# Map step of the hyperbolic attention: constants as immediates, a VectorE reciprocal, and five calls reordered on three engines

## The diff under test

Three VectorE operations of the map (L683, L689, L690) take their constant as an immediate of tensor_scalar, where they read it as a broadcast second tensor. The inverse of the norm comes from a VectorE reciprocal and not from a third exponential on ScalarE. On VectorE the series is called ahead of the normalisation of L2, and the first half of the src values ahead of that of T1. On ScalarE the map's exponentials come behind the exponentials of L3 and T2, and the exponential of T0 ahead of the arccosh of L2. On GpSimd the shift of T0 comes ahead of the mask of L1.

```diff
--- before.py
+++ after.py
@@ -279,8 +279,6 @@
     mapped = sb("mapped", [P, GT, 2, C])
     m_mink, m_norm, m_ep, m_en, m_cosh2, m_s, m_p, m_x, m_log, m_sinh2, m_rn, m_small = (
         sb(f"map_{n}", [P, n_h]) for n in ("mink", "norm", "ep", "en", "cosh2", "s", "p", "x", "log", "sinh2", "rn", "small"))
-    norm_floor = sb("norm_floor", [P, 1])
-    to_all = lambda ap: ap[:, 0:1].broadcast_to([P, n_h])
     row_max = {s: sb(f"row_max_{s}", [P, ring[s], H]) for s in ring}
     room = [TOKENS + 2 * GATES * C]
 
@@ -337,7 +335,6 @@
             def _(dve):
                 nc.vector.memset(eps5[:, :], 1e-5)
                 nc.vector.memset(eps6[:, :], 1e-6)
-                nc.vector.memset(norm_floor[:, :], 1e-8)
                 nc.vector.memset(m.zero_row[:, :], 0.0)
                 nc.vector.memset(one[:, :], 1.0)
                 for k in V:
@@ -680,14 +677,14 @@
         dve.wait_ge(S["map_v"], 1)
         nc.vector.tensor_tensor(m_x[:, :], m_x[:, :], sq4[:, :, 0], ALU.subtract).then_inc(S["map_v"], 1)
         dve.wait_ge(S["map_v"], 2)
-        nc.vector.tensor_tensor(m_mink[:, :], m_x[:, :], to_all(norm_floor), ALU.max).then_inc(S["mink"], 1)
+        nc.vector.tensor_scalar(m_mink[:, :], m_x[:, :], 1e-8, None, ALU.max).then_inc(S["mink"], 1)
         dve.wait_ge(S["mink"], 1)
 
     def map_series_vector(dve, S, U):
         if not U.pre:
             return
-        nc.vector.tensor_tensor(m_x[:, :], m_mink[:, :], to_all(one), ALU.min).then_inc(S["map_v"], 1)
-        nc.vector.tensor_tensor(m_small[:, :], m_mink[:, :], to_all(one), ALU.is_lt).then_inc(S["map_small"], 1)
+        nc.vector.tensor_scalar(m_x[:, :], m_mink[:, :], 1.0, None, ALU.min).then_inc(S["map_v"], 1)
+        nc.vector.tensor_scalar(m_small[:, :], m_mink[:, :], 1.0, None, ALU.is_lt).then_inc(S["map_small"], 1)
         dve.wait_ge(S["map_v"], 3)
         nc.vector.tensor_scalar(m_p[:, :], m_x[:, :], 1.0 / 362880, None, ALU.mult).then_inc(S["map_v"], 1)
         for n, coeff in enumerate((1.0 / 5040, 1.0 / 120, 1.0 / 6)):
@@ -706,26 +703,26 @@
         act.wait_ge(S["norm"], 1)
         nc.scalar.activation(m_ep[:, :], m_norm[:, :], ACT.Exp).then_inc(S["exps"], 1)
         nc.scalar.activation(m_en[:, :], m_norm[:, :], ACT.Exp, scale=-1.0).then_inc(S["exps"], 1)
-        nc.scalar.activation(m_rn[:, :], m_log[:, :], ACT.Exp, scale=-0.5).then_inc(S["exps"], 1)
         nc.scalar.activation(spike_e[:, :], qk[:, :, 2 * C], ACT.Exp, scale=-1.0).then_inc(S["spike_e"], 1)
 
     def map_scale_vector(dve, S, U):
         if not U.pre:
             return
-        dve.wait_ge(S["exps"], 3)
+        dve.wait_ge(S["exps"], 2)
         nc.vector.tensor_tensor(m_cosh2[:, :], m_ep[:, :], m_en[:, :], ALU.add).then_inc(S["cosh2"], 1)
         nc.vector.tensor_tensor(m_sinh2[:, :], m_ep[:, :], m_en[:, :], ALU.subtract).then_inc(S["map_e"], 1)
-        dve.wait_ge(S["map_e"], 1)
+        nc.vector.reciprocal(m_rn[:, :], m_norm[:, :]).then_inc(S["map_e"], 1)
+        dve.wait_ge(S["map_e"], 2)
         nc.vector.scalar_tensor_tensor(out=m_s[:, :], in0=m_sinh2[:, :], scalar=0.5, in1=m_rn[:, :],
                                        op0=ALU.mult, op1=ALU.mult).then_inc(S["map_e"], 1)
-        dve.wait_ge(S["map_e"], 2)
+        dve.wait_ge(S["map_e"], 3)
 
         nc.vector.scalar_tensor_tensor(out=m_p[:, :], in0=m_p[:, :], scalar=1.0, in1=m_s[:, :],
                                        op0=ALU.add, op1=ALU.subtract).then_inc(S["map_e"], 1)
-        dve.wait_ge(S["map_e"], 3)
+        dve.wait_ge(S["map_e"], 4)
         dve.wait_ge(S["map_small"], 1)
         nc.vector.tensor_tensor(m_p[:, :], m_p[:, :], m_small[:, :], ALU.mult).then_inc(S["map_e"], 1)
-        dve.wait_ge(S["map_e"], 4)
+        dve.wait_ge(S["map_e"], 5)
         nc.vector.tensor_tensor(m_s[:, :], m_s[:, :], m_p[:, :], ALU.add).then_inc(S["map_s"], 1)
         dve.wait_ge(S["map_s"], 1)
         dve.wait_ge(S["cosh2"], 1)
@@ -1147,8 +1144,8 @@
                 arccosh_scalar(act, S, U, "L1")
                 turned_scalar(act, S, U, "S3", 0)
                 turned_scalar(act, S, U, "S3", 1)
+                exp_scalar(act, S, U, "T0")
                 arccosh_scalar(act, S, U, "L2")
-                exp_scalar(act, S, U, "T0")
                 turned_scalar(act, S, U, "L0", 1)
                 turned_scalar(act, S, U, "L0", 0)
                 exp_scalar(act, S, U, "L1")
@@ -1166,9 +1163,9 @@
                 src_k_scalar(act, S, U)
                 turned_scalar(act, S, U, "T1", 1)
                 turned_scalar(act, S, U, "T1", 0)
-                map_exps_scalar(act, S, U)
                 exp_scalar(act, S, U, "L3")
                 exp_scalar(act, S, U, "T2")
+                map_exps_scalar(act, S, U)
                 turned_scalar(act, S, U, "L3", 1)
                 turned_scalar(act, S, U, "L3", 0)
                 exp_scalar(act, S, U, "T3")
@@ -1231,10 +1228,10 @@
                 max_vector(dve, S, U, "L3")
                 back_vector(dve, S, U, "L1")
                 map_norm_vector(dve, S, U)
+                map_series_vector(dve, S, U)
                 back_vector(dve, S, U, "L2")
-                map_series_vector(dve, S, U)
+                src_values_vector(dve, S, U, 0)
                 back_vector(dve, S, U, "T1")
-                src_values_vector(dve, S, U, 0)
                 map_scale_vector(dve, S, U)
                 mapped_vector(dve, S, U)
                 back_vector(dve, S, U, "L3")
@@ -1264,8 +1261,8 @@
                 arg_gpsimd(pool, S, U, "L1")
                 shift_gpsimd(pool, S, U, "L0")
                 arg_gpsimd(pool, S, U, "L2")
+                shift_gpsimd(pool, S, U, "T0")
                 mask_gpsimd(pool, S, U, "L1")
-                shift_gpsimd(pool, S, U, "T0")
                 shift_gpsimd(pool, S, U, "L1")
                 mask_gpsimd(pool, S, U, "L2")
                 arg_gpsimd(pool, S, U, "L3")
```

## The program it belongs to

```python
def _expmap0_split(u):
    mink = -u[..., :1] ** 2 + jnp.sum(u[..., 1:] ** 2, axis=-1, keepdims=True)
    nomin = jnp.sqrt(jnp.maximum(mink, 1e-08))
    time = jnp.cosh(nomin)
    space = jnp.sinh(nomin) * u[..., 1:] / nomin
    return (time, space)
```

## Where the time went without the edit

| | before |
|---|---|
| median of three runs | 2093.08 us (2091.81 to 2096.76) |
| the profiled execution | 2091.81 us, span 2090.0 us |
| PE busy | 1756.2 us, 84% |
| DVE busy | 1524.8 us, 73% |
| ACT busy | 1002.5 us, 48% |
| POOL busy | 779.3 us, 37% |
| L581 POOL, subtract the row maximum | 64 times, 1907 ns each |
| L683 DVE, the floor under the norm | 8 times, median 1884 ns, minimum 292 ns |

### Profiler output for the unedited kernel

How to read it: one execution, slowest core, us unless ns; L and a number is a source line. 1 busy time by engine, 2 the same in 40 slices (tenths; PEclk the granted TensorE clock), 3 DMA queues, 4 the chain that set the end, 5 groups by cost and what they waited for, 6 DMA issues and landing times. The chain is left out here.

```text
span 2090.0 us, 41388 instructions
## 1 busy us (share of the span) xinstructions
PE 1756.2 (84%) x15854; PEld 1249.1 (60%) x15854; DVE 1524.8 (73%) x3305; ACT 1002.5 (48%) x1969; POOL 779.3 (37%) x493
## 2 busy tenths in 40 slices
PE   2578778778888789986797999999998469999997
PEld 1356557556566568876574877878777334555443
DVE  3578888888787625658536999999996368888863
ACT  1657767667668344432233444444443234444442
POOL 0545836737548210116305666666653000000000
PEclk9978787787687779996798999999999579999999
DMA  2110101101103052000120000000000000000000
GB/s 79 48 48 2 49 13 38 49 6 44 49 6 84 2 139 77 1 1 16 52 70 15 7 6 6 7 5 6 7 2 2 10 6 11 11 11 11 11 5 10
DMA packets 91850, 53.49 MB, mean 26 GB/s; under 512 B 19941, under 2 KB 87046, under 8 KB 91656
## 3 DMA queue, kind: packets, MB, share of 16 engines
q1 hardware_dynamic: 89608, 46.65, 8.0%
q0 software_dynamic: 2048, 4.20, 0.7%
HBM read 25.21 MB, written 25.62 MB: 24 GB/s over the span
## 5 line engine op out<-in xcount | busy, mean ns | idle before, releaser
L2493 ACT ACTIVATE arena<-upper_banks 128x512 f32<-128x512 f32 x128 | 75.8, 593 | 163.3 <-PE upper_banks L2453 161.6
L3004 ACT ACTIVATE arena<-lower_banks,moe_b 128x512 f32<-128x512 f32 x128 | 87.9, 686 | 136.0 <-PE lower_banks L2994 126.5
L581 POOL TENSOR_TENSOR score_mha<-score_mha,row_max_mha 128x1024 f32<-128x1024 f32 x64 | 121.7, 1907 | 54.5 <-DVE row_max_mha L519 54.5
L468 ACT ACTIVATE arena<-upper_banks 128x512 f32<-128x512 f32 x192 | 107.2, 592 | 71.3 <-PE upper_banks L439 42.9
L439 PE MATMUL upper_banks<-ident,score_mha 128*128 128x128 f32 x512 | 109.7, 363 | 26.9 <-ACT arena L468 14.7
L2409 POOL TENSOR_TENSOR arena<-arena,fw_g 128x1024 f32<-128x1024 f32 x32 | 103.5, 3236 | 70.2 <-DVE arena L2396 70.2
L3020 PE MATMUL upper_banks<-arena,moe_w 128*128 128x512 f32 x256 | 124.6, 595 | 0.0
L2994 PE MATMUL lower_banks<-c_xT,moe_w 128*128 128x512 f32 x256 | 123.1, 598 | 0.0
L3013 DVE TENSOR_TENSOR arena<-arena,lower_banks 128x512 f32<-128x512 f32 x128 | 86.7, 682 | 49.7 <-ACT arena L3004 47.7
L2423 POOL TENSOR_TENSOR arena<-arena 128x1024 f32<-128x1024 f32 x32 | 103.5, 3233 | 51.4 <-DVE arena L2418 51.4
L439 PEld LDWEIGHTS upper_banks<-ident,score_mha 128*128 128x128 f32 x512 | 80.0, 187 | 64.7 <-ACT score_mha L565 32.3
(11 more groups left out here) (491 smaller groups left out, 5001.3 us busy)
## 6 DMA issues: line engine op xcount, KB each, us to landing
routed_rows<-zero_row SPq DMA_DIRECT2D x9, 2048.0 KB, 9.4
ctx_cur<-in_ctx_dram SPq DMA_DIRECT2D x16, 256.0 KB, 2.9
arena<-routed_rows SPq DMA_DIRECT2D x39, 64.0 KB, 1.8
expert_rows<-arena SPq DMA_DIRECT2D x39, 64.0 KB, 1.5
moe_w<-in_L_ffn_W_dram SPq DMA_DIRECT2D x2, 1024.0 KB
out_dram<-arena SPq DMA_DIRECT2D x8, 256.0 KB, 2.3
arena<-in_mask_Bx1x1xS_ff_dram SPq DMA_DIRECT2D x16, 64.0 KB, 2.8
arena<-in_L_ffn_W_dram SPq DMA_DIRECT2D x8, 128.0 KB
```

The lines of the kernel that those rows point to most:

```text
L468: nc.scalar.activation(PT[:, 4 * half:4 * half + 4, :], pair[2][:, 512 * half:512 * half + 512].rearrange("k (p q) -> k p q", p=4), ACT.Copy)\
L581: nc.gpsimd.tensor_tensor(sc, sc, bcast(row_max[stream][:, u % ring[stream], :], 2, SEQ), ALU.subtract)\
L3004: nc.scalar.activation(plan.hid[:, e % plan.ring, c, :], bank(i % 2), ACT.Relu, bias=w["moe1_b1"][:, e, c:c + 1])\
```

## Expected

The prediction took the late part of a middle stage to hang on VectorE, whose normalisation of L2 releases TensorE's value matmuls of T1. It summed 2093 + 12 + 2 = 2107 us, between 2096 and 2116.

## Measured

Run time went up by 0.59%.

| | before | after |
|---|---|---|
| median, same comparison | 2096.01 us (5 runs) | 2108.58 us (5 runs) |
| ratio, 95% interval | | 1.0059, 1.0041 to 1.0078 |
| profiled execution / its span | 2091.81 / 2090.0 us | 2104.67 / 2102.9 us |
| six full stages, ScalarE table load to table load | 491.15 us | 503.71 us |
| from there to the end of the span | 1470.1 us | 1469.2 us |

The changed kernel is slower by 12.6 us, 0.6%. In the profiled pair the span grew by 12.9 us, and the six full stages grew by 12.56 us. The time behind them (span less the start of the stage that follows them, 619.87 us before, 633.71 us after) did not grow.

A forecast was written before the change was run, and what follows sets the result against it.

The forecast's parts named there:

- The hold: VectorE's SBUF operations before L2's normalisation stretch until GpSimd's tensor_tensor ends: L683 took 1.88 us, L532 1.46 us; tensor_scalar held as well.
- The rival: If tensor_scalar with constants escapes GpSimd's hold, L2's normalisation ends about 2 us earlier, giving 2081 us; faster by over 0.3%: 0.14.
- the reciprocal: On VectorE, replacing an ACT exponential: adds under 0.3 us, mostly into VectorE's waits.
- The size of the delay: Series waits for GpSimd's shift until 593.25, needs about 1.5 us; L2's normalisation ends near 595.6, 2.0 us later.
- TensorE was said to pass the whole delay on: From T1's value matmuls TensorE works without a gap worth naming, so L2's delay passes on: six stages, +12 us.
- The earlier T0: T0's shift on GpSimd starts L1's mask about 0.9 us later; a third to a half lost in six stages: +2 us.
- Twelve and two us: Forecast sum over six stages: +12 us from the series ahead of L2's normalisation, +2 us from T0's swap.

## Review

### Why the prediction was right, and where its terms were off

The forecast was 2107 us with slower as the likely direction; 2108.58 us was measured, 1.0059 of the time before. Forecast was a growth of 14 us from 2093 us; measured was a growth of 12.6 us from 2096.01 us. That the two totals lie within 2 us of each other is in part luck.

**The main cause.** The change runs the six-instruction series of the map on VectorE ahead of the normalisation of unit L2, and most of the series then runs between the end of GpSimd's last tensor_tensor of the stage (the shift of T3, which subtracts the row maximum) and that normalisation. Before, L2's normalisation ended 0.36 us behind the end of this shift; after, 2.22 us behind it. TensorE's value matmuls of T1 wait for the normalisation. Moving the series ahead and changing nothing else took the kernel from 2093.15 to 2107.1 us, ratio 1.0064 (1.0046 to 1.0081). Putting it back in the changed kernel left 1.0018 (1.0004 to 1.0032).

**The hold.** The argument was that VectorE's small SBUF operations last until GpSimd's running tensor_tensor ends, and that the normalisation was late for this reason already before. The runs bear it out. In the changed kernel the first series operation took 1.82 us and ended 0.08 us behind GpSimd's shift of T3; its neighbour of the same shape took 0.21 us. When GpSimd's shift was made to wait until L2 was normalised, the same operation took 0.23 us and the changed kernel 2090.75 us, ratio 0.9990 (0.9976 to 1.0004) to the kernel before. This run does not show that the hold is the loss. Before the change the same shift held the scaling inside L2's normalisation, 1.46 us for 0.23. From the end of the floor (the maximum with 1e-8 under the norm) to the end of the normalisation it took 2.12 us before, 4.00 after and 2.39 with the late shift. Without the holds (1.23 us before, 1.6 after) 0.89 us is left before and 2.4 after: the series adds 1.5 us by its own work, and the hold grew by 0.4 us. With the late shift the normalisation still ended 56.19 us into the stage, 0.57 us later than before; in the time no loss was left.

The Trainium skill, page "GPSIMD Engine Reference", section "8. Key points", says that GpSimd's SBUF interfaces are shared with VectorE and that contention arises with VectorE instructions that have two SBUF inputs or run in a 2-port performance mode. The trace agrees for the two-input form of the floor: 1884 ns beside GpSimd's shift and 292 ns without it.

**Immediates are held too.** The rival was that a tensor_scalar with a constant would escape the hold and make the kernel about 12 us faster. (By the unheld times, 0.23 us for the floor and 2.39 us from there to the normalisation, it would have been about 1.4 us a stage and 8 us, an estimate.) With the three immediates and the reciprocal alone the floor took 1817 ns (226 ns in the first stage, where GpSimd is idle) and the kernel 2095.29 us, ratio 1.0003. The Trainium skill, page "DVE: opcode table, instruction layouts, handler registers and perf-mode slots", section "7. Perf-mode slots", states that the one-source two-port mode engages at fp32 too. The 1817 ns of the single-input form agree; in which mode it ran no run shows.

**The size of the delay.** Forecast was L2's normalisation 2.0 us later by the series. Counted from the stage's start, it ended at 57.81 us after (607.92 less 550.11) and at 55.62 us before (593.59 less 537.97): 2.19 us later, and 2.16 to 2.20 us in all six full stages. Of this 0.37 us stood already where the map's norm begins (50.12 against 49.75 us), and 1.82 us came from there to the normalisation. The forecast added the whole 1.5 us of the series behind the end of the shift; measured were 1.25 us, since its first operation had run by then.

**A step that holds only in sum: TensorE was said to pass the whole delay on.** Over the six stages it did, nearly: the values of T1 started 13.05 us later in all, and the stages grew by 12.56 us. Stage by stage, what follows that start was between 0.71 us longer and 0.64 us shorter than before. In the stage read closely it was 0.49 us shorter, and the stage grew by 1.70 us and not by 2.19. Behind the wait TensorE ran at the lower clock for some time there in both kernels, and that time was shorter after. This is the view of busy time by stretch of the kernel before (stretch and its length; busy us and count of PE, PEld, DVE, ACT, POOL; granted clock; DMA):

```profile
593.74:599.04 5.30, 5.30 (x48) 5.25 (x49) 4.31 (x17) 2.62 (x5) 0.00 (x0) 0.50 0.01 3
```

and of the changed kernel over the same 48 matmul records:

```profile
608.07:613.13 5.06, 5.00 (x48) 4.80 (x49) 3.56 (x11) 1.23 (x3) 0.00 (x0) 0.57 0.01 3
```

A granted clock of 0.50 is the lower level, 1.2 GHz, through the whole stretch; 0.57 has part of it at 2.4 GHz. From the start of T1's values to the next transposes it took 5.30 us before and 5.06 us after, so 0.24 us came back there, and the other 0.25 us in those transposes themselves (0.88 against 0.63 us). TensorE had been idle for 2.91 and 5.01 us ahead of these stretches. The length of the wait alone does not decide the clock behind it: in the first full stage of the kernel before the values of T1 took 1.11 us behind a wait of 3.19 us, where they took 1.90 us behind the 2.91 us here.

**A term mis-sized: the reciprocal.** It was put at under 0.3 us and takes 0.94 us on 128 by 128 elements. That it falls mostly into VectorE's waits was right: with the forms alone the kernel took 1.0003 of the time before (0.9991 to 1.0015). In the changed kernel VectorE reached L3's normalisation at 614.85 us and found it released at 614.80, so the wait of 0.46 us there was used up exactly.

**The earlier T0.** The forecast was 2 us lost, because the mask of L1 starts later and the row maximum behind it was already waiting. That wait grew from 0.59 to 1.46 us, and GpSimd waited 1.33 us for the maximum. Made alone, this swap gave 1.0018 (1.0001 to 1.0036), about 4 us with 2 us inside the interval. In five of the six stages of its trace the floor started 0.35 to 0.38 us later than before, which gives the 2 us; what the time has beyond that stays open.

**The sum.** Twelve and two us were forecast. The six full stages of the profiled pair grew by 12.56 us, 2.1 us each. In the one read closely 1.82 us came from the series with its hold, 0.37 us from the earlier T0, and 0.49 us came back on TensorE behind the wait. In all six the delay was the same within 0.04 us. The parts measured one by one (1.0064, 1.0018 and 1.0003) add up to more than the whole, 1.0059, and the intervals allow it.

### What to carry to other kernels

Where GpSimd streams long SBUF instructions back to back, a short VectorE instruction with its inputs in SBUF, other than a reduction, can cost what is left of GpSimd's, not its own 0.2 us; so put instructions that read PSUM or reduce there, and everything that another engine waits for ahead of those that can be held. Count a hold on both sides of a change: the normalisation was held before as well, and what the move added was mainly the series' own 1.5 us. Changing a two-input operation into one with an immediate does not escape that. Before moving a chain ahead of a normalisation or a release, look at which engine is idle behind that release: here it was TensorE, 2.91 us before and 5.01 us after. Delaying the GpSimd instruction until the waited-for one has ended is another way: with all of the change in place it took the time from 1.0059 to 0.9990 of that before.

### What the runs showed of the hardware

A VectorE reciprocal on fp32 costs by its elements far more than other operations: 0.94 us for 128 elements a partition, 0.26 us for 16 read from PSUM, where a scalar_tensor_tensor on 128 takes 0.29 us. Two kinds of VectorE instruction were seen to run beside GpSimd's shifts without being held, in the kernel before: the reciprocal that reads PSUM (0.26 us at 591.51 us, GpSimd busy from 591.29 to 593.23) and the tensor_reduce of 896 elements (1.07 us at 587.72, GpSimd busy from 587.39 to 589.30). A held instruction shows in the profile as a long busy time and not as idle time, so neither the waits nor the idle columns name the hold; only the spread of one instruction's durations (226 to 1820 ns for the floor as a tensor_scalar) and the neighbouring engine's end time do. TensorE's granted clock varied between stages of identical work, and so did their lengths: with T0 alone moved, stages at 0.81 took 81.23 and 81.48 us and those at 0.74 took 84.77 and 84.87 us. The mean clock of a stage does not order the lengths, as the stage at 0.71 took 82.80 us. The spread is larger than a loss of 2 us a stage that one might look for in a single trace.
